# Paced gathers, and the first dense tile inside the last recurrent stretch

## The chip, the cores and the metric

The kernel runs on one core of one Trainium2 chip. The metric is device time in microseconds (us); lower is better. PE is TensorE, DVE is VectorE, ACT is ScalarE, POOL is GpSimd, and SP is SyncE, which only issues transfers here.

## The reference

It is a recommendation model for 1024 sessions, all in float32:

```python
sess = concat([emb_item[past_interactions_sess], emb_act[past_actions_sess]], axis=2)   # 1024 x 30 x 256
sess = _bigru_layer(sess, gru_wih0, gru_whh0, gru_bih0, gru_bhh0)    # two directions, H = 64
sess = _bigru_layer(sess, gru_wih1, gru_whh1, gru_bih1, gru_bhh1)
pooled_sess = max(sess, axis=1)
# a step: r, z = sigmoid(..); n = tanh(p_n + r * (h @ whh_n.T + bhh_n)); h = (1 - z) * n + z * h
x = _bn(concat([e_item, pooled, e_price, e_city, e_last, e_impidx, item_inter, item_last, pooled_sess,
                e_lci, e_lcimp, e_lii, item_lc, imp_last, e_cp]))    # 15 features of 128
h = relu(x @ w1.T + b1)                                              # 1852 units
h = _bn(concat([cont_features, h, sum_sq, sq_sum, second, sq_cont, neighbor_prices]))
h = relu(h @ w2.T + b2)                                              # 256 units
return sigmoid(h @ wout + bout)
```

`_bn` normalises each column over the batch. `pooled` is the maximum of ten gathered item rows (the past columns).

## The kernel before

**The recurrent part.** The batch is cut into two chunks of 512. Both directions of a layer sit in one tile, 64 partitions each. `ORDER` lists 120 positions q, each one step of a layer and chunk. Five stages follow:

| stage | q | what alternates |
|---|---|---|
| A | 0 to 14 | layer 0, chunk 0, alone |
| B | 15 to 44 | layer 0, chunk 0 and chunk 1 |
| C | 45 to 74 | layer 1, chunk 0 and layer 0, chunk 1 |
| D | 75 to 104 | layer 1, chunk 0 and chunk 1 |
| E (the last stretch) | 105 to 119 | layer 1, chunk 1, alone |

Each engine walks `ORDER` in its own written order. For a position PE makes the input product (`x_product`, lines 530 and 533) and the state product (`h_product`, 559 and 568). ACT makes r (736), z (738, 739) and tanh (746); DVE does lines 977 to 991 and ends with the new state h. In layer 0 the states go to memory, and SP loads them back for layer 1 (`load_x`, lines 322 and 323). The load for step S + 2 is issued once the input product of step S is done, so it is two rounds ahead; a round is two positions.

The products land in one of two sets of four PSUM banks (`bank_set`). In stages B to D the set is the chunk. In the last stretch it alternates, so the input product of q + 1 can run while the gates of q still read theirs.

**The gathers.** POOL gathers embedding rows with indirect DMAs of 128 rows, 64 KB (line 423). Session rows come first, then single features (`feature`, eight gathers each), then nine past columns (`past_column`) through a ring of four slots. DVE takes the running maximum (`past_max`) at the positions of `PAST_AT`. The features are transposed on PE at the positions of `JOB_AT`, most of them in stages C and D.

**The features in the last stretch.** ACT normalises one feature a position (`normalise_feature`, lines 768 and 771, two float32r parts), and DVE makes its low part (`feature_low`, line 1018). The session feature, the eleventh of those multiplied this way, needs the last state: its maximum, its statistics (1099) and a fold come after q = 119. Four more features are small tables, multiplied through one-hot rows (`table_product`, line 626, the DVE chain `tables`, lines 1078 to 1082, and `onehot_products`, line 640).

**The dense part.** The first layer has 15 tiles of 128 units. A tile's weights w1r are loaded by SP (409), split into a high part by ACT (`split_hi`, 753) and a low part by DVE (`split_lo`, 1013). `dense1` then runs, for each half of the batch, eleven features with three matmuls each (line 634) and three one-hot matmuls; between the halves stands the table product of the next tile, which needs that tile's weights. `dense2` (664, twelve matmuls) multiplies a normalised tile into the second layer. Its inputs, y_hi (833), y_lo (1092) and the split w2, exist once, so each waits for the product before it. PE's order before: tile 0; tile 1 with the product of the "other" rows between its halves; then `dense2` of tile m, `dense1` of tile m + 2, and so on. In a loop turn DVE does `normalise` (1048 to 1064), `second_low`, `split_lo`, `tables`.

SP's loop, quoted because of its order:

```python
sp.wait_ge(s_lo, m + 1)
sp.wait_ge(s_tp, m + 1)
sp.dma_start(w1r[:, u], d["w1"][m + 2]).then_inc(s_w1[u], 16)     # 409
sp.wait_ge(s_ylo, m + 3)                                           # 410: low part of tile m
sp.dma_start(w2r[:, u], d["w2"][:, m + 2]).then_inc(s_w2[u], 16)
```

Of the kernel before, what the change touches and what calls it, by code (L numbers as in the profile page):

```python
# [5 lines left out]
ALU = mybir.AluOpType  # L6
# [7 lines left out]
P = 128  # L14
H = 64
T = 30
# [3 lines left out]
CW = B // C  # L20
PAIRS = T // 2
NPAST = 10
FT = 15
MT = 15
# [13 lines left out]
NS = 4  # L38
FD = FT - NS
# [11 lines left out]
HALF = PAIRS  # L51
# [19 lines left out]
PAST_AT = {AT[1, 0, 7 + k]: k + 1 for k in range(NPAST - 1)}  # L71
NORM_AT = {ALONE + 1 + k: k for k in range(FD - 1)}
W_HI_AT, W_LO_AT = ALONE + FD, ALONE + FD + 1
# [8 lines left out]
def rec_kernel(nc, d, out):  # L82
# [5 lines left out]
    with ctx:  # L88
# [189 lines left out]
        def col(j):  # L278

            return ids_ok[:, j * BT:(j + 1) * BT]  # L280
# [138 lines left out]
        def _(pool):  # L419
            pool.wait_ge(s_idok, 3)  # L420

            def gather(dst, idx, table, done):
                pool.indirect_dma_start(dst, None, table,  # L423
                                        bass.IndirectOffsetOnAxis(ap=idx.bitcast(U32), axis=0)).then_inc(done, 16)
# [10 lines left out]
            def feature(slot, column, table):  # L435
                for b in range(BT):
                    gather(E[:, slot, b, :], col(column)[:, b:b + 1], d[table], s_fgath[slot])

            def past_column(k):

                pool.wait_ge(s_t, QUARTERS)
                if k > 4:
                    pool.wait_ge(s_fpool, k - 4)
                for b in range(BT):
                    gather(ring[:, k % 4, b // 4, b % 4, :], col(T + k)[:, b:b + 1], d["emb_item"], s_fring[k % 4])
# [3 lines left out]
            pool.wait_ge(s_px[0], T + 1)  # L449
# [3 lines left out]
            feature(G_LAST, T + NPAST + G_LAST, "emb_item")  # L453
            feature(G_ITEM, T + NPAST + G_ITEM, "emb_item")
# [18 lines left out]
        def _(pe):  # L473
# [109 lines left out]

            pe.wait_ge(s_start, 1)
# [34 lines left out]

            def table_product(par, w_w1, w_m1e, bank=None):  # L620

                bank = 2 * par if bank is None else bank
                pe.wait_ge(s_w1[par], w_w1)
                pe.wait_ge(s_m1e, w_m1e)
                for t in range(NS):
                    last = nc.tensor.matmul(ps[32 * t:32 * t + 32, bank, 0:P], emb_n[:, t, :], w1r[:, par, t, :],
                                            start=True, stop=True, tile_position=(0, 32 * t))
                last.then_inc(s_tp, 1)

            def feature_products(par, half, k):  # L630

                bank, cols = ps[:, 2 * par + half, :], slice(half * CW, (half + 1) * CW)
                for w, x in ((w_lo, x_hi), (w_hi, x_lo), (w_hi, x_hi)):
                    nc.tensor.matmul(bank, w[:, par, k, :], x[:, k, cols], start=(k == 0 and w is w_lo), stop=False,  # L634
                                     skip_group_check=True)

            def onehot_products(par, half):

                for part_k in range(3):
                    last = nc.tensor.matmul(ps[:, 2 * par + half, :], tab[:, par, part_k, :],  # L640
                                            feat_oh[:, half * CW:(half + 1) * CW], start=False, stop=(part_k == 2),
                                            skip_group_check=True)
                last.then_inc(s_m1, 1)

            def dense1(m, par, w_w1, w_m1e, between=None):

                pe.wait_ge(s_lo, m + 1)
                pe.wait_ge(s_tab, 5 * m + 5)
                for half in range(2):
                    for k in range(FD):  # L650
                        feature_products(par, half, k)
                    onehot_products(par, half)
                    if half == 0:
                        table_product(1 - par, w_w1, w_m1e)
                        if between is not None:
                            between()

            def dense2(n, start=False, stop=False):

                pe.wait_ge(s_ylo, n + 1)  # L660
                for w, x in ((w2_lo, y_hi), (w2_hi, y_lo), (w2_hi, y_hi)):
                    for m2 in range(2):
                        for half in range(2):
                            last = nc.tensor.matmul(ps[:, 4 + 2 * m2 + half, :], w[:, m2 * P:(m2 + 1) * P],  # L664
                                                    x[:, half * CW:(half + 1) * CW], start=(start and w is w2_lo),
                                                    stop=(stop and w is w2_hi and x is y_hi), skip_group_check=True)
                last.then_inc(s_m2, 1)

            pe.wait_ge(s_z[1], 2 * T - 1)
            pe.wait_ge(s_t2[1], 2 * T - 1)  # L670
            pe.wait_ge(s_embn, 1)
            table_product(0, 16, 2, 2)

            pe.wait_ge(s_lo, 1)
            for k in range(FD):
                pe.wait_ge(s_app, k + 1)
                for half in range(2):
                    feature_products(0, half, k)
                if k == 5:
# [12 lines left out]
            dense2(MT - 1)  # L692

            dense1(MT - 1, 0, (MT // 2 + 1) * 16, 2 * MT)
# [11 lines left out]
        def _(act):  # L706
# [67 lines left out]
            for q, (l, c, S) in enumerate(ORDER):  # L774
# [39 lines left out]
            split_hi(1, 1, 16, None)  # L814
# [51 lines left out]
        def _(dve):  # L866
# [147 lines left out]

            def feature_low(k):

                dve.wait_ge(s_xhi, k + 1)
                V.tensor_tensor(x_lo[:, k, :], XH[:, NS + k, :], x_hi[:, k, :], ALU.subtract).then_inc(s_app, 1)

            for q in range(len(ORDER)):  # L1020
# [19 lines left out]
                if q == W_LO_AT:  # L1040
                    split_lo(0, 0, None)

# [23 lines left out]
            def tables(m, par, w_m1, bank=None):  # L1066

                def step(k, ins):
                    ins.then_inc(s_tab, 1)
                    dve.wait_ge(s_tab, m * 5 + k)  # L1070
                    dve.sem_inc(s_tick_dve, 1)

                dve.wait_ge(s_tp, m + 1)
                dve.sem_inc(s_tick_dve, 1)
                if w_m1 is not None:
                    dve.wait_ge(s_m1, w_m1)
                src = ps[:, 2 * par if bank is None else bank, 0:P]
                step(1, V.tensor_copy(tab[:, par, 0, :], src))
                step(2, V.tensor_tensor(tab_rest[:, 0, :], src, tab[:, par, 0, :], ALU.subtract))
                step(3, V.tensor_copy(tab[:, par, 1, :], tab_rest[:, 0, :]))  # L1080
                step(4, V.tensor_tensor(tab_rest[:, 1, :], tab_rest[:, 0, :], tab[:, par, 1, :], ALU.subtract))
                V.tensor_copy(tab[:, par, 2, :], tab_rest[:, 1, :]).then_inc(s_tab, 1)

# [154 lines left out]
```

## Time and profile before

| | |
|---|---|
| timed runs | 1126.0, 1132.55, 1129.42 us; median 1129.42 |
| profiled execution | 1121.29 us, its span 1119.3 us |
| mean granted clock of TensorE | 0.954 |
| busy share | PE 88%, DVE 58%, ACT 43%, POOL 34% |
| chain that ended last | PE 75%, DVE 8%, DMA 6%, SP's queue 5%, ACT 4% |
| gathers in the page's list | ring x312 (a part of them session rows), 314.1 us busy, 1007 ns each |
| stage C | first input product 369.36 us, first of stage D 548.93 us |

The profile shows one execution; its times count from the first instruction. A busy PE is not a PE at full speed: the granted clock has two levels here, and matmuls at the lower one take twice as long. Idle time of an engine costs only where the chain of waits runs through it. A matmul group's start is the sound number; its end is modelled.

### The profile page before, as it was taken

Reading aid. Unit: us, or ns where it says so; the run is one execution under the profiler, and the core shown is the slowest. Engines: PE = TensorE matmul, PEld = TensorE weight load, DVE = VectorE, ACT = ScalarE, POOL = GpSimd, SP = SyncE. Lnnn points to the kernel's source line nnn. Section 1 sums busy time; section 2 is a strip of 40 time slices with the busy share of each in tenths; the row PEclk is TensorE's granted clock in tenths of the full one; section 3 lists DMA queues with packets and bytes.
Section 4 is the critical chain, followed back from the end, with each engine's and each line's share of the span. In section 5 each row is a group of like instructions: output and inputs, shape, how many; then the busy total and the mean of one; then the engine's idle time right before and its main releaser. Section 6 shows DMA issues by size and latency. Waiting matters only on the chain.

```text
span 1119.3 us, 14057 instructions
## 1 busy us (share of the span) xinstructions
PE 986.7 (88%) x5010; PEld 437.1 (39%) x5010; DVE 651.3 (58%) x1126; ACT 485.8 (43%) x695; POOL 378.8 (34%) x373
## 2 busy tenths in 40 slices
PE   1577877899999997996899999888899999999996
PEld 0122222233333222321222222222377777777774
DVE  5133233566666676674778989878874434343341
ACT  0134333455555554552455566678542112121212
POOL 6777777777772477773003000000000000000000
PEclk9988888899999998998999899989999999999998
DMA  6998899997795699999453333223202211112110
GB/s 101 97 79 100 70 70 93 77 105 121 108 104 97 109 100 139 99 95 93 134 175 107 91 99 90 82 75 89 74 9 72 80 40 60 59 40 80 40 45 0
DMA packets 46019, 95.10 MB, mean 85 GB/s; under 512 B 14542, under 2 KB 18058, under 8 KB 45964
## 3 DMA queue, kind: packets, MB, share of 16 engines
q0 software_dynamic: 11520, 23.62, 33.3%
q1 hardware_dynamic: 34444, 70.77, 20.1%
q8 instruction: 32, 0.52, 0.2%
q14 instruction: 23, 0.19, 0.1%
HBM read 77.83 MB, written 15.86 MB: 84 GB/s over the span
## 4 chain that ended last, share of the span: by engine, by line
PE 75%; DVE 8%; DMA 6%; SPq 5%; ACT 4%; issue 1%; DVEq 0%; ACTq 0%
PE ps L634 20%; PE ps L530 19%; PE ps L559 9%; PE ps L568 8%; PE ps L533 7%; DMA xs<-layer_h_T 5%; PE ps L664 4%; PE ps L487 2%; DVE r L977 2%; DVE r L980 2%; ACT r L746 2%; PE ps L640 2%; PE ps L539 2%; SPq L322 1%; SPq L323 1%
## 5 line engine op out<-in xcount | busy, mean ns | idle before, releaser
L423 POOL DMA_INDIRECT ring<-in_emb_item,ids_ok x312 | 314.1, 1007 | 103.9 <-issue 92.1
L977 DVE SCALAR_TENSOR_TENSOR r<-ps,bhh,r 128x512 f32<-128x512 f32 x120 | 90.0, 750 | 260.7 <-PE ps L568 259.0
L530 PE MATMUL ps<-XH,wx 128*64 128x512 f32 x432 | 127.0, 717 | 32.3 <-ACT XH L716 30.6
L736 ACT ACTIVATE r<-ps,brz 128x512 f32<-128x512 f32 x120 | 82.5, 687 | 167.9 <-PE ps L559 167.9
L559 PE MATMUL ps<-h,wh 64*64 64x512 f32 x928 | 131.8, 618 | 22.1 <-DVE h L991 22.1
L530 PE MATMUL ps<-xs,wx 128*64 128x512 f32 x480 | 125.1, 645 | 27.7 <-DMA xs<-layer_h_T 20.6
L634 PE MATMUL ps<-x_hi,w_lo 128*128 128x512 f32 x330 | 130.5, 395 | 0.0
L634 PE MATMUL ps<-x_hi,w_hi 128*128 128x512 f32 x330 | 128.6, 390 | 0.0
L634 PE MATMUL ps<-x_lo,w_hi 128*128 128x512 f32 x330 | 128.4, 389 | 0.0
L568 PE MATMUL ps<-h,wh 64*64 64x512 f32 x464 | 120.6, 597 | 0.0
L746 ACT ACTIVATE r<-r,bih 128x512 f32<-128x512 f32 x120 | 86.5, 721 | 40.8 <-DVE r L980 40.6
L841 ACT ACTIVATE h<-ps,b 128x512 f32<-128x512 f32 x30 | 20.5, 687 | 185.3 <-PE ps L640 185.3
L986 DVE SCALAR_TENSOR_TENSOR r<-z,r 128x512 f32<-128x512 f32 x120 | 84.2, 701 | 6.8 <-ACT r L746 6.7
L991 DVE TENSOR_TENSOR h<-zh,r 128x512 f32<-128x512 f32 x120 | 85.0, 709 | 4.1
L980 DVE TENSOR_TENSOR r<-r,ps 128x512 f32<-128x512 f32 x120 | 82.4, 687 | 4.1
L738 ACT ACTIVATE z<-ps,brz 64x512 f32<-64x512 f32 x120 | 82.2, 685 | 3.1
L739 ACT ACTIVATE z<-ps,brz 64x512 f32<-64x512 f32 x120 | 81.7, 681 | 1.5
L982 DVE TENSOR_TENSOR zh<-z,h 128x512 f32<-128x512 f32 x116 | 79.4, 684 | 0.0
L530 PEld LDWEIGHTS ps<-xs,wx 128*64 128x64 f32 x480 | 30.8, 143 | 116.1 <-issue 83.1
L716 ACT ACTIVATE XH<-ps 128x512 f32<-128x512 f32 x54 | 31.8, 588 | 95.5 <-PE ps L487 95.5
L1048 DVE BATCH_NORM_STATS2 st<-h 128x6 f32<-128x512 f32 x30 | 20.7, 691 | 86.7 <-ACT h L841 84.8
L530 PEld LDWEIGHTS ps<-XH,wx 128*64 128x64 f32 x432 | 30.1, 156 | 100.4 <-issue 63.9
(145 smaller groups left out, 1173.4 us busy)
## 6 DMA issues: line engine op xcount, KB each, us to landing
xs<-layer_h_T SPq DMA_DIRECT2D x232, 128.0 KB, 2.8
layer_h_T<-h SPq DMA_DIRECT2D x60, 256.0 KB, 7.1
w1r<-in_w SPq DMA_DIRECT2D x16, 960.0 KB, 4.9
ring<-in_emb_item,ids_ok POOLq DMA_INDIRECT x312, 7.1
act_rows<-small_ids SPq DMA_DIRECT2D x28, 128.0 KB, 8.4
w2r<-in_w SPq DMA_DIRECT2D x17, 128.0 KB, 2.2
E<-in_emb_item,ids_ok POOLq DMA_INDIRECT x32, 7.6
xs<-h SPq DMA_DIRECT2D x4, 128.0 KB, 2.6
```

What stands on the lines that cost most here:

```text
L423: pool.indirect_dma_start(dst, None, table, bass.IndirectOffsetOnAxis(ap=idx.bitcast(U32), axis=0)).then_inc(done, 16)
L530: nc.tensor.matmul(ps_rz(q, bank)[rows, :], wx[l][:, f, gate, :], x[f], start=True, stop=False, skip_group_check=True)
L559: last = nc.tensor.matmul(ps_rz(q, bank)[rows, :], wh[l][f * H:(f + 1) * H, 0, gate * H:(gate + 1) * H], old[f * H:(f + 1) * H, :], start= ...
L568: last = nc.tensor.matmul(ps[rows, PS_HN, :], wh[l][rows, 1, rows], old[rows, :], start=True, stop=True, skip_group_check=True)
L634: nc.tensor.matmul(bank, w[:, par, k, :], x[:, k, cols], start=(k == 0 and w is w_lo), stop=False, skip_group_check=True)
L736: nc.scalar.activation(r[:, c, :], ps_rz(q, 0), ACT.Sigmoid, bias=brz[:, l, 0:1]).then_inc(s_r[c], 1)
L738: nc.scalar.activation(z[0:H, c, :], swapped[H:P, :], ACT.Sigmoid, bias=brz[H:P, l, 1:2])
L746: nc.scalar.activation(n[:, c, :], r[:, c, :], ACT.Tanh, bias=bih[:, l, 2:3]).then_inc(s_n[c], 1)
L977: V.scalar_tensor_tensor(r[:, c, :], ps[:, PS_HN, :], bhh[:, l, 2:3], r[:, c, :], ALU.add, ALU.mult)\
L980: V.tensor_tensor(r[:, c, :], r[:, c, :], ps_xn(q), ALU.add).then_inc(s_t2[c], 1)
L986: V.scalar_tensor_tensor(n[:, c, :], z[:, c, :], 1.0, n[:, c, :], ALU.subtract, ALU.mult)\
L991: V.tensor_tensor(h[:, c, M % 4, :], zh[:, c, :], n[:, c, :], ALU.subtract).then_inc(s_h[c], 1)
```

## The change

- **Gathers.** The wait ahead of the city feature (for chunk 0's first input product of layer 1) goes, so city and the first past column follow at once. The last-item and item features and the nine past columns are paced: each six gathers wait for one more input product of chunk 0 in layer 1. `PAST_AT` moves the nine maxima from steps 7 to 15 to steps 6, 7, 9, 10, 11, 13, 14, 15 and 17 (stage C ends with step 14).
- **Last stretch.** `bank_set` no longer alternates; the four banks set free take tile 0. From q = 108, PE multiplies one feature of tile 0 after each state product. The weight split of tile 0 moves to the stretch's start, that of tile 1 to its end (ACT at q = 116, DVE at 117); tables(0) stand on DVE at q = 117, tables(1) at q = 119, ahead of the session statistics.
- **After it.** Tile 0's one-hot products, tile 1's first half, then the session feature of both, then tile 1's second half. The table product of tile 2 stands inside that half.
- **Dense loop.** The product of the other rows moves from tile 1 to tile 2, and `dense2` of tile m now follows `dense1` of tile m + 2. In tile 2 it stands ahead of the table product. DVE does `split_lo` and `tables` ahead of `second_low`.

The helpers of the dense part move up in the file; of the moved text only what differs is shown.

```diff
-PAST_AT = {AT[1, 0, 7 + k]: k + 1 for k in range(NPAST - 1)}
+PACE = 6
+PAST_AT = {AT[1, 0, step]: k + 1 for k, step in enumerate((6, 7, 9, 10, 11, 13, 14, 15, 17))}
-W_HI_AT, W_LO_AT = ALONE + FD, ALONE + FD + 1
+W_LO_AT = ALONE + 1
+DENSE_AT = {ALONE + 3 + k: k for k in range(FD - 1)}
+LAST = len(ORDER) - 1
...
-            return (q % 2 if q < HALF else (c if q < ALONE else (q - ALONE + 1) % 2))
+            return (q % 2 if q < HALF else c)
...
+            def pace():
+                if paced[0] % PACE == 0:
+                    pool.wait_ge(s_px[0], T + 1 + paced[0] // PACE)
+                paced[0] += 1
...
-            pool.wait_ge(s_px[0], T + 1)
             feature(G_CITY, T + NPAST + G_CITY, "emb_city")
             feature(G_POOL, T, "emb_item")
             pool.wait_ge(s_px[1], HALF + 1)
-            feature(G_LAST, T + NPAST + G_LAST, "emb_item")
-            feature(G_ITEM, T + NPAST + G_ITEM, "emb_item")
+            feature(G_LAST, T + NPAST + G_LAST, "emb_item", True)
+            feature(G_ITEM, T + NPAST + G_ITEM, "emb_item", True)
...
                     if half == 0:
-                        table_product(1 - par, w_w1, w_m1e)
                         if between is not None:
                             between()
+                        table_product(1 - par, w_w1, w_m1e)
...
+                if q in DENSE_AT:
+                    k = DENSE_AT[q]
+                    if k == 0:
+                        pe.wait_ge(s_z[0], 2 * T)
+                        pe.wait_ge(s_t2[0], 2 * T)
+                        pe.wait_ge(s_embn, 1)
+                        table_product(0, 16, 2, 2)
+                        pe.wait_ge(s_lo, 1)
+                    pe.wait_ge(s_app, k + 1)
+                    for half in range(2):
+                        feature_products(0, half, k)
+                if q == LAST - 1:
                     pe.wait_ge(s_tab, 5)
                     table_product(1, 16, 2)
+
             for half in range(2):
-                onehot_products(0, half)
-
-            pe.wait_ge(s_sum, 4)
-            dense1(1, 1, 32, 4, between=lambda: dense2(1, start=True))
+                onehot_products(0, half, False)
+            pe.wait_ge(s_lo, 2)
+            pe.wait_ge(s_tab, 10)
+            for k in range(FD - 1):
+                feature_products(1, 0, k)
+            onehot_products(1, 0, False)
+            pe.wait_ge(s_app, FD)
+            for half in range(2):
+                feature_products(0, half, FD - 1, True)
+            feature_products(1, 0, FD - 1, True)
+            pe.wait_ge(s_t1, len(ORDER))
+            for k in range(FD - 1):
+                feature_products(1, 1, k)
+                if k == FD // 2:
+                    table_product(0, 32, 4)
+            feature_products(1, 1, FD - 1)
+            onehot_products(1, 1)
+
+            dense1(2, 0, 32, 6, between=lambda: dense2(1, start=True))
             with pe.Fori(0, MT // 2 - 1) as i:
                 for u in range(2):
-                    m = i * 2 + u
-                    dense2(m + 2)
-                    dense1(m + 2, u, (i + (u + 3) // 2 + 1) * 16, m * 2 + 6)
+                    dense2(i * 2 + u + 2)
+                    dense1(i * 2 + u + 3, 1 - u, (i + (u + 4) // 2 + 1) * 16, (i * 2 + u + 3) * 2 + 2)
             dense2(MT - 1)
-
-            dense1(MT - 1, 0, (MT // 2 + 1) * 16, 2 * MT)
             dense2(MT)
             dense2(MT + 1, stop=True)
...
-                if q == W_HI_AT:
-                    split_hi(0, 0, 16, None)
+                if q == LAST - 3:
+                    split_hi(1, 1, 16, None)
                 if q == ALONE:
...
+                    split_hi(0, 0, 16, None)
...
-            split_hi(1, 1, 16, None)
...
                 if q == W_LO_AT:
                     split_lo(0, 0, None)
+                if q == LAST - 2:
+                    tables(0, 0, None, 2)
+                    split_lo(1, 1, None)
+                if q == LAST:
+                    tables(1, 1, None)
...
-            tables(0, 0, None, 2)
             feature_low(FD - 1)
             dve.wait_ge(s_rows, 1)
-            split_lo(1, 1, None)
-            tables(1, 1, None)
...
                     normalise(u, m, h1[:, u, :], bass.ds(m, 1), m * 7 + 7)
-                    second_low(m + 2, u, (i + 1) * 16, h1[:, u, :])
                     split_lo(m + 2, u, m * 2 + 2)
                     tables(m + 2, u, m * 2 + 2)
+                    second_low(m + 2, u, (i + 1) * 16, h1[:, u, :])
```

## Rows read from the trace of the kernel before

**Rows 1.** Waits of PE, 371 to 549 us: total us, times, longest.
```profile
PE ps L530 <- DMA xs<-layer_h_T: 20.6, 6, 8.8
```
**Rows 2.** Chain of waits, 480 to 515 us: start, us, what.
```profile
487.95 23.27 DMA xs<-layer_h_T
```
**Rows 3.** The page's DMA issues: count, size, us to landing.
```profile
xs<-layer_h_T SPq DMA_DIRECT2D x232, 128.0 KB, 2.8
```
**Rows 4.** Timeline of PE, stage C: start, us, line, [idle before <-releaser].
```profile
457.35 1.94 PE L530 MATMUL ps<-xs,wx 128*64 128x512 f32 x8
...
468.25 1.94 PE L530 MATMUL ps<-xs,wx 128*64 128x512 f32 x8
...
511.27 3.68 PE L530 MATMUL ps<-xs,wx 128*64 128x512 f32 x8 [8.84 <-DMA xs<-layer_h_T]
...
537.86 3.43 PE L530 MATMUL ps<-xs,wx 128*64 128x512 f32 x8 [2.60 <-DMA xs<-layer_h_T]
```
**Rows 5.** Timeline of PE around and in the last stretch.
```profile
708.33 1.09 PE L559 MATMUL ps<-h,wh 64*64 64x512 f32 x8
...
712.00 1.94 PE L530 MATMUL ps<-xs,wx 128*64 128x512 f32 x8 [1.74 <-DVE r L980]
...
714.72 1.09 PE L559 MATMUL ps<-h,wh 64*64 64x512 f32 x8
...
729.45 1.99 PE L559 MATMUL ps<-h,wh 64*64 64x512 f32 x8 [3.96 <-DVE h L991]
...
737.06 1.09 PE L559 MATMUL ps<-h,wh 64*64 64x512 f32 x8
...
801.65 1.09 PE L559 MATMUL ps<-h,wh 64*64 64x512 f32 x8 [1.27 <-DVE h L991]
```
**Rows 6.** Timeline of PE, dense part.
```profile
814.29 0.43 PE L626 MATMUL ps<-w1r,emb_n 128*32 128x128 f32 x8 [1.93 <-DVE tab L1082]
...
831.53 1.19 PE L664 MATMUL ps<-y_hi,w_lo 128*128 128x512 f32 x4
...
842.36 1.28 PE L664 MATMUL ps<-y_hi,w_lo 128*128 128x512 f32 x4
...
853.54 0.43 PE L626 MATMUL ps<-w1r,emb_n 128*32 128x128 f32 x8
...
1097.76 1.28 PE L664 MATMUL ps<-y_hi,w_lo 128*128 128x512 f32 x4
...
1104.88 2.07 PE L664 MATMUL ps<-y_hi,w_lo 128*128 128x512 f32 x4 [4.00 <-DVE w_lo L1094]
```
**Rows 7.** DMA queues, 444 to 488 us: packets, MB, share of 16 engines.
```profile
q0 software_dynamic: 911, 1.88, 77.9%
q1 hardware_dynamic: 1442, 2.62, 18.6%
```
**Rows 8.** Windows view: length, PE, PEld, DVE, ACT, POOL busy, clock, DMA share, GB/s.
```profile
345.00:361.00 16.00, 16.00 (x100) 5.37 (x98) 10.30 (x17) 8.92 (x15) 0.00 (x0) 1.00 0.30 65
```
**Rows 9.** Timeline of ACT, last stretch and dense part.
```profile
788.16 1.36 ACT L753 ACTIVATE w_hi<-w1r 128x1408 fp32r<-128x1408 f32 x1
...
834.60 1.06 ACT L833 ACTIVATE y_hi<-h 128x1024 fp32r<-128x1024 f32 x1 [1.81 <-PE ps L664]
```
**Rows 10.** Timeline of DVE, last stretch and dense part.
```profile
796.31 1.62 DVE L1013 TENSOR_TENSOR w_lo<-w1r,w_hi 128x1408 fp32r<-128x1408 f32 x1
...
808.28 1.29 DVE L1099 BATCH_NORM_STATS2 st<-XH 128x6 f32<-128x512 f32 x2
...
812.31 0.29 DVE L1078 CAST tab<-ps 128x128 bf16<-128x128 f32 x1
...
832.49 0.81 DVE L1064 TENSOR_SCALAR h<-h,fold 128x1024 f32<-128x1024 f32 x1
```
**Rows 11.** Timeline of SP's queue, dense part.
```profile
838.04 0.33 SPq L409 DMA_DIRECT2D w1r<-in_w  x1
```
**Rows 12.** Line 409, issue to landing.
```profile
DMA to landing us min/median/max: 4.6/4.8/7.1
```

More of the change, by code:

```diff
@@ L433, in _, with feature @@
                                s_gath[i % 4][f])
-            def feature(slot, column, table):
+            paced = [0]
+            def pace():
+                if paced[0] % PACE == 0:
+                    pool.wait_ge(s_px[0], T + 1 + paced[0] // PACE)
+                paced[0] += 1
+            def feature(slot, column, table, spread=False):
                 for b in range(BT):
+                    if spread:
+                        pace()
                     gather(E[:, slot, b, :], col(column)[:, b:b + 1], d[table], s_fgath[slot])
@@ L444, in past_column @@
                 for b in range(BT):
+                    pace()
                     gather(ring[:, k % 4, b // 4, b % 4, :], col(T + k)[:, b:b + 1], d["emb_item"], s_fring[k % 4])
@@ L582, in row_sums, with table_product @@
                     last.then_inc(s_rows, 1)
+            def table_product(par, w_w1, w_m1e, bank=None):
+                bank = 2 * par if bank is None else bank
+                pe.wait_ge(s_w1[par], w_w1)
+                pe.wait_ge(s_m1e, w_m1e)
+                for t in range(NS):
+                    last = nc.tensor.matmul(ps[32 * t:32 * t + 32, bank, 0:P], emb_n[:, t, :], w1r[:, par, t, :],
+                                            start=True, stop=True, tile_position=(0, 32 * t))
+                last.then_inc(s_tp, 1)
@@ new lines, in feature_products @@
+            def feature_products(par, half, k, last=False):
+                bank, cols = ps[:, 2 * par + half, :], slice(half * CW, (half + 1) * CW)
+                for w, x in ((w_lo, x_hi), (w_hi, x_lo), (w_hi, x_hi)):
+                    mm = nc.tensor.matmul(bank, w[:, par, k, :], x[:, k, cols], start=(k == 0 and w is w_lo),
+                                          stop=(last and x is x_hi and w is w_hi), skip_group_check=True)
+                if last:
+                    mm.then_inc(s_m1, 1)
@@ new lines, in onehot_products, with dense1 @@
+            def onehot_products(par, half, last=True):
+                for part_k in range(3):
+                    mm = nc.tensor.matmul(ps[:, 2 * par + half, :], tab[:, par, part_k, :],
+                                          feat_oh[:, half * CW:(half + 1) * CW], start=False,
+                                            stop=(last and part_k == 2), skip_group_check=True)
+                if last:
+                    mm.then_inc(s_m1, 1)
+            def dense1(m, par, w_w1, w_m1e, between=None):
+                pe.wait_ge(s_lo, m + 1)
+                pe.wait_ge(s_tab, 5 * m + 5)
+                for half in range(2):
+                    for k in range(FD):
+                        feature_products(par, half, k)
+                    onehot_products(par, half)
+                    if half == 0:
+                        if between is not None:
+                            between()
+                        table_product(1 - par, w_w1, w_m1e)
@@ new lines, in dense2 @@
+            def dense2(n, start=False, stop=False):
+                pe.wait_ge(s_ylo, n + 1)
+                for w, x in ((w2_lo, y_hi), (w2_hi, y_lo), (w2_hi, y_hi)):
+                    for m2 in range(2):
+                        for half in range(2):
+                            last = nc.tensor.matmul(ps[:, 4 + 2 * m2 + half, :], w[:, m2 * P:(m2 + 1) * P],
+                                                    x[:, half * CW:(half + 1) * CW], start=(start and w is w2_lo),
+                                                    stop=(stop and w is w2_hi and x is y_hi), skip_group_check=True)
+                last.then_inc(s_m2, 1)
@@ L618, in _ @@
                     transpose_quarter(*second)
[L620 to L653, printed above, removed]
-                        table_product(1 - par, w_w1, w_m1e)
-                        if between is not None:
-                            between()
@@ L658, in dense2 @@
[L658 to L679, printed above, removed]
+                if q in DENSE_AT:
[7 more added lines that the diff above has]
+                    pe.wait_ge(s_app, k + 1)
+                    for half in range(2):
+                        feature_products(0, half, k)
@@ L1064, in normalise @@
                 V.tensor_scalar(src, src, fold2[:, par, 2:3], fold2[:, par, 4:5], ALU.mult, ALU.add).then_inc(s_norm, 1)
[L1066 to L1082, printed above, removed]
             def second_low(n, slot, w_w2, src):
```

16 lines of the change are left out of this document (added).

## The prediction

> **What bounds the kernel now.** I read the waits of PE over stage C first, then the chain of waits there, then PE's timeline there and in the last stretch, then the dense part on all engines. Positions are called q (0 to 119).
>
> In stage C, PE waits 20.6 us in six waits, all for loads of layer 0's states [rows 1]. In the chain one such load takes 23.27 us [rows 2]; the usual one lands in 2.8 [rows 3]. After such a wait PE also runs slowly: the eight L530 matmuls of 1.94 us take 3.68 after 8.84 us of idleness and 3.43 after 2.60 [rows 4], which is the lower of the clock's two levels (1.2 instead of 2.4 GHz). A round (two positions) without a wait and with two feature jobs takes 468.25 - 457.35 = 10.9 us [rows 4]; without the jobs I estimate 9.6.
>
> In the last stretch (q 105 to 119) one chunk is left, and the latency of a step binds: (801.65 - 737.06)/11 = 5.87 us [rows 5]. In the dense part PE binds: thirteen tiles from 842.36 to 1097.76, 19.65 us each, without a wait [rows 6]; a tile has 84 large matmuls, so 0.234 us each with the table product.
>
> **Pacing.** From 444 to 488 us the two queues held the 16 engines for 77.9% and 18.6% [rows 7]: they are full. The gather queue moved 1.88 MB, 28.7 gathers of 64 KB, so 44 x 0.779/28.7 = 1.19 us of all engines for each; loads and stores took 44 x 0.186 = 8.2 us for 2.62 MB, 3.1 us per MB. A round loads 0.5 MB, stores 0.25 MB on average and fetches some action rows: 0.83 MB, 2.6 us. Before, 104 gathers fall into stage C: 104 x 1.19 + 15 x 2.6 = 163 us of work for a stage that PE could do in 5 x 10.9 + 10 x 9.6 = 150.5. After, the sixteen of city and first past column no longer wait for layer 1 and go out ahead of it, where the engines were busy 0.30 of the time [rows 8]; 88 stay: 144 us, 96% of the stage. POOL may issue six when chunk 0's input product of a round is done; behind that wait on POOL stand only later gathers. Checked one by one, each past column's last gather goes out two or three rounds ahead of its new maximum, and a ring slot's maximum comes before its next gather, so the changed maximum positions cost nothing. Two of the maxima now lie in stage D instead of one; DVE there has room, and PE needs that state only two positions later.
>
> Gain: the 20.6 us of waits, and an estimated 6.7 for the slow clock behind them (three longer waits at 1.5 to 2.9 each): 27.3. I take 26; the ends are 15 (half the waits come back) and 27.3.
>
> The Trainium skill ("DMA: Bandwidth & Descriptors", Queues, rings and completion order) says that each DMA engine goes round the queues that have work, packet by packet. By the packet counts of rows 7 a gather packet holds an engine 0.60 us and a load packet 0.09, so by that rule a load met by gathers is slowed some sixfold, 2.8 to about 18 us, which the 23.27 of rows 2 bears out. That speaks against a pace that only thins the gathers: a load issued two rounds (19 us) ahead would land just in time, and with a little less lead part of the waits would stay; by it the gain would lie nearer the lower end, 15.
>
> **The last stretch.** The bank set is now fixed to the chunk, so the input product of q+1 waits for the z gate and the tanh argument of q. This stands once in the trace: 708.33 (state product), 712.00 (input product, waiting for DVE r), 714.72: a step of 6.39 instead of 5.87 [rows 5]. The six feature matmuls (1.4 us) fit between the state product's end (1.9 us in) and the input product's start (3.67 in), so they cost nothing; were that cover gone, 1.4 a step.
> - The first weight split (1.36 us on ACT [rows 9]) now stands ahead of the r gate of q=106: the state for q=107 comes 1.36 later, at 730.8. The input product of 107 was done long before; now it starts 5.87 - 3.67 = 2.2 before that state, at 728.6, after 5.7 us without matmuls, so at the low clock: 2.72 + 2.6. State product 107 at 733.9 instead of 729.45. The slow step that followed it (7.61 [rows 5]) becomes 6.39. At q=108: +3.3.
> - Eleven steps at 0.52: +5.7.
> - At q=117 DVE has the maximum (0.69), tables(0) (five chained operations, 812.31 to 814.29 [rows 6, 10]: 1.98) and the second weight split (1.62 [rows 10]) behind the state; by my estimate the next r product is due 2.6 us after that state: +1.7. PE then idles some 3 us, so the last input product runs slowly: +1.7 (0 to 2.9).
> Sum +12.4 (10 to 15).
>
> **The start of the dense part.** E is the moment the last state is done; before it is 807.45, 0.83 us (the maximum and gaps) ahead of the session statistics at 808.28 [rows 10], and after it comes 12.4 later. Ten of eleven features of tile 0 (60 matmuls, 14 us) are done, but PE cannot use the time: tile 1 waits for tables(1), tile 2 for a long chain. That chain from E: maximum and tables(1), now ahead of the session statistics, 2.75 with gaps; from the statistics to the end of tile 0's normalisation it was 833.30 - 808.28 = 25.0 [rows 10], less 2.4 because ACT's and DVE's work on tile 1's weights moved away (between 1.4 and 3.6): 22.6; then the split of tile 2's weights 1.6 and tables(2) 2.0. Tile 2 starts at E + 29.0. PE's own work (tile 1, the rest of tile 0) ends about E + 26 and so hides behind it.
>
> Then a wait the trace does not show. The second layer of the other rows now runs between tile 2's halves, and the table product of tile 3 stands behind it. SP loads tile 3's weights only when tile 0's low part is made (line 410), and that needs the second layer's previous product, the one that just ran. From the start of that product to SP's issue it takes 838.04 - 831.53 = 6.5 us [rows 6, 11], to landing 4.8 more [rows 12]: 11.3, against 2.8 of matmuls. PE stands for 8.5 us, and runs slowly after. So from E: 29.0 + 8.4 (half) + 11.3 + 8.5 (half) + 5.1 of slow clock behind the two waits (2 to 6) = 62.3.
>
> In the loop the same chain starts with the second-layer product ahead of the tile: weights after 11.3, table product due after 853.54 - 842.36 = 11.18 [rows 6]. I add 0.3 a tile (0 to 0.6): 12 x (19.65 + 0.3) = 239.4. The last tile ends at E + 301.7; before at 1097.76, E + 290.3. **+11.4** (6 to 16).
>
> **The tail.** Before, the last second-layer product starts 1104.88 - 1097.76 = 7.12 us after the last tile [rows 6]. After, two of them are left to wait for each other through one buffer: product 14 starts at 0; the high part of the next input follows at 834.60 - 831.53 = 3.07 [rows 6, 9], its inputs are ready 2.7 later (the 3.44 from there to SP's issue, less two issues); product 15 from 5.8 to about 10; high part 10.3, inputs 13.0. **+6** (5 to 7.5).
>
> **Sum.** -26 + 12.4 + 11.4 + 6 = +3.8 us. The profiled execution took 1121.29, 8 us under the median and below the fastest of the three timed runs; I add the difference to the median: 1129.4 + 3.8 = 1133. If the 8 us are further waits in stage C, pacing takes up to 8 more, which the range holds.
>
> **The rivals.**
> - *Pacing is too weak* (slower). One mechanism: a gather costs so much of the engines that six in a short round are too many. It decides from (9.6 - 2.6)/6 = 1.17 us; rows 7 give 1.19, over the whole stage 96%. Against: the long rounds drain what the short ones leave. Half the waits return: +11 to 13, 1146. Chance 0.18. That all of them return, as where the loads are late for another reason than gathers: 1159, 0.04.
> - *The dense waits are cheaper* (faster). The clock stays up behind the waits of 3 us (a 1.93 us wait in rows 6 left the matmuls fast) and the weights land in 4.6: about 9 us of slow clock and 3.6 of loop go: 1120. Chance 0.17.
> - *The change does what its shape says*: PE is handed work throughout, and the 14 us show in full: -27 + 10 - 14 + 5 = -26, 1103. Against it stands the load order at line 410. Chance 0.06.
>
> **How the numbers follow.** My forecast, the two halves nearly cancelling, has 0.55; its own range is 1125 to 1142. The range reaches to 1115 and 1150, which takes in the cheaper dense part and the weak pacing, and leaves out the two ends. Half a percent (5.6 us) is about what a measurement of this kernel can tell from no change. Faster by more: most of the cheap dense part, the full gain, and a little of the forecast, 0.24. Slower by more: weak pacing, no gain, and 0.17 of the forecast, 0.39. Within: 0.37.
>
> **What would show it.** In the changed profile: no wait of PE for the state loads in stage C and a stage of about 151 us instead of 180; in the last stretch input products waiting for DVE r or ACT z and steps of 6.39; PE waiting some 5 us for tables(1) right after, then for tables(2), and once 8 us at the table product for the first-layer weights; loop tiles of 19.6 to 20.2; 13 us from the last tile to the last second-layer product. I am wrong if state loads still hold PE, if the steps stay at 5.9, or if the 8 us wait is not there.

## The result, and the profile after

The changed kernel takes **1121.75 us** (1118.95 to 1123.09), the kernel before 1129.42: a ratio of 0.9933, with a 95% interval of 0.9907 to 0.9960. It is faster by 7.7 us; I had forecast 1133, slower by 3.6. The profiled execution of after took 1121.75 us, its span 1120.0. That of before took 1121.29, span 1119.3: laid side by side, the two profiles differ by 0.7 us, the medians by 7.7. In parts, in us:

| part | before | after | difference | forecast |
|---|---|---|---|---|
| start to the first input product of stage C | 369.36 | 371.24 | +1.9 | 0 |
| stage C | 179.57 | 153.22 | -26.3 | -26 |
| stage D (to the input product of q 105) | 163.07 | 161.95 | -1.1 | 0 |
| from there to the last state product | 89.65 | 99.34 | +9.7 | +12.4 |
| to the end of the last tile | 296.11 | 306.16 | +10.0 | +11.4 |
| last tile to last second-layer product | 7.12 | 12.91 | +5.8 | +6 |
| the rest | 14.4 | 15.2 | +0.8 | 0 |

Together that is the 0.7 us by which the spans differ, within rounding. (The forecasts are the prediction's terms; a 0 stands where it had none.)

The waits of PE over the whole execution after (line <- what it waited for: total us, times, longest):

```profile
PE ps L543 <- DVE r L1009: 15.6, 10, 5.5
PE ps L603 <- DMA w1r<-in_w: 14.9, 10, 8.2
PE ps L611 <- DVE tab L1060: 6.6, 2, 5.2
PE ps L644 <- DVE w_lo L1128: 5.5, 2, 2.7
...
PE ps L603 <- ACT h L870: 2.3, 1, 2.3
...
PE ps L543 <- DMA xs<-layer_h_T: 1.1, 1, 1.1
```

Of the 20.6 us for state loads [rows 1], 1.1 are left. What is new stands above it: input products that wait for the r product, the loads of w1r, the tables, and the tail. The same places in PE's timeline after (start, us, line, in brackets the idle time and its releaser):

```profile
371.24 2.84 PE L543 MATMUL ps<-xs,wx 128*64 128x512 f32 x8 [2.66 <-ACT xs L789]
...
524.46 1.94 PE L543 MATMUL ps<-xs,wx 128*64 128x512 f32 x8
...
686.41 1.94 PE L543 MATMUL ps<-xs,wx 128*64 128x512 f32 x8 [1.74 <-DVE r L1009]
...
702.93 3.68 PE L543 MATMUL ps<-xs,wx 128*64 128x512 f32 x8 [5.46 <-DVE r L1009]
...
713.87 1.09 PE L572 MATMUL ps<-h,wh 64*64 64x512 f32 x8
...
720.41 1.09 PE L572 MATMUL ps<-h,wh 64*64 64x512 f32 x8
...
777.99 1.09 PE L572 MATMUL ps<-h,wh 64*64 64x512 f32 x8
...
783.02 1.94 PE L543 MATMUL ps<-xs,wx 128*64 128x512 f32 x8 [2.58 <-DVE r L1009]
...
785.75 1.09 PE L572 MATMUL ps<-h,wh 64*64 64x512 f32 x8
...
794.26 0.77 PE L611 MATMUL ps<-x_hi,w_lo 128*128 128x512 f32 x1 [5.18 <-DVE tab L1060]
...
820.23 0.47 PE L611 MATMUL ps<-x_hi,w_lo 128*128 128x512 f32 x1 [1.44 <-DVE tab L1060]
...
828.30 1.28 PE L644 MATMUL ps<-y_hi,w_lo 128*128 128x512 f32 x4
...
839.65 0.66 PE L603 MATMUL ps<-w1r,emb_n 128*32 128x128 f32 x8 [8.23 <-DMA w1r<-in_w]
...
849.71 1.28 PE L644 MATMUL ps<-y_hi,w_lo 128*128 128x512 f32 x4
...
862.30 0.43 PE L603 MATMUL ps<-w1r,emb_n 128*32 128x128 f32 x8 [1.54 <-DMA w1r<-in_w]
...
1091.91 1.28 PE L644 MATMUL ps<-y_hi,w_lo 128*128 128x512 f32 x4
1097.77 1.20 PE L644 MATMUL ps<-y_hi,w_lo 128*128 128x512 f32 x4 [2.74 <-DVE w_lo L1128]
1104.82 1.19 PE L644 MATMUL ps<-y_hi,w_lo 128*128 128x512 f32 x4 [2.74 <-DVE w_lo L1128]
```

Read from the top: stage C from 371.24 to 524.46; the input product of q 107 that waits 5.46 us and runs slowly; nine steps from 720.41 to 777.99, 6.40 us each, against 5.87 [rows 5]; the waits for tables(1) and, at tile 2, tables(2); the table product of tile 3, 8.23 us late; the two second-layer products of the tail. SP's queue gives that load's issue:

```profile
834.90 0.33 SPq L412 DMA_DIRECT2D w1r<-in_w  x1
```

That is 6.6 us after the second-layer product of 828.30, as in the loop before [rows 6, 11].

### The profile page after: what moved, and what is told of

The parts are those of the page before. It is cut to its first block, busy times and chain, and to the rows that moved or that the text cites. A ratio compares the mean times of both kernels' runs of the same rounds, so it can differ in the third digit from the quotient of the medians.

```text
span 1120.0 us, 14044 instructions
## 1 busy us (share of the span) xinstructions
PE 987.1 (88%) x4995; PEld 440.1 (39%) x5010; DVE 650.4 (58%) x1126; ACT 483.6 (43%) x695; POOL 380.0 (34%) x373
## 4 chain that ended last, share of the span: by engine, by line
PE 74%; DVE 8%; DMA 7%; ACT 5%; issue 3%; SPq 2%; DVEq 0%; ACTq 0%
PE ps L543 22%; PE ps L611 12%; PE ps L572 10%; PE ps L546 9%; PE ps L581 9%; DMA w1r<-in_w 4%; PE ps L644 4%; PE ps L500 2%; DVE r L1006 2%; DVE r L1009 2%; PE ps L552 2%; DMA xs<-layer_h_T 1%; ACT y_hi L862 1%; PE ps L557 1%; ACT r L775 1%
## 5 line engine op out<-in xcount | busy, mean ns | idle before, releaser
L543 PE MATMUL ps<-xs,wx 128*64 128x512 f32 x480 | 121.8, 629 | 21.0 <-DVE r L1009 13.9
L611 PE MATMUL ps<-x_hi,w_lo 128*128 128x512 f32 x330 | 133.8, 405 | 6.6 <-DVE tab L1060 6.6
L572 PE MATMUL ps<-h,wh 64*64 64x512 f32 x928 | 129.8, 609 | 3.3 <-DVE h L1020 3.3
L581 PE MATMUL ps<-h,wh 64*64 64x512 f32 x464 | 119.2, 591 | 0.0
L862 ACT ACTIVATE y_hi<-h 128x1024 fp32r<-128x1024 f32 x15 | 15.9, 1060 | 153.5 <-PE ps L644 153.5
L611 PEld LDWEIGHTS ps<-x_hi,w_lo 128*128 128x128 f32 x330 | 63.2, 192 | 30.8 <-issue 10.9
L543 PEld LDWEIGHTS ps<-XH,wx 128*64 128x64 f32 x432 | 29.8, 154 | 99.5 <-issue 63.0
```

The lines of the kernel that those rows point to most:

```text
L543: nc.tensor.matmul(ps_rz(q, bank)[rows, :], wx[l][:, f, gate, :], x[f], start=True, stop=False, skip_group_check=True)
L572: last = nc.tensor.matmul(ps_rz(q, bank)[rows, :], wh[l][f * H:(f + 1) * H, 0, gate * H:(gate + 1) * H], old[f * H:(f + 1) * H, :], start= ...
L581: last = nc.tensor.matmul(ps[rows, PS_HN, :], wh[l][rows, 1, rows], old[rows, :], start=True, stop=True, skip_group_check=True)
L611: mm = nc.tensor.matmul(bank, w[:, par, k, :], x[:, k, cols], start=(k == 0 and w is w_lo), stop=(last and x is x_hi and w is w_hi), skip_ ...
```

## The experiments

My theory was that pacing gives back all of the waits, that the dense part costs what the timeline shows, and that the error is the price of the waits on the chip where the timed runs were made. The rivals were that the dense part is cheaper than its profile, and that the gathers' gain comes from elsewhere. The runs fell on two chips; on one the kernel before took 1129.41 us, on the other 1118.46 and 1120.53. All ratios are to the kernel before on the same chip. The chips were used at different times, so "chip" below may stand for the time as well.

### The two halves alone, on the chip of 1129 us

The kernel before again:

> The kernel before, unchanged, profiled once more. Theory 1 (executions of the kernel before differ by how long PE waits for state loads in stage C, and the execution profiled first waited less than most): stage C is longer than 179.6 us by about as much as the time lies above 1121 us, so about 187 us at 1129. Rival (the 8 us lie elsewhere): stage C stays at 179.6 within 1.5 us whatever the time.

Measured: 1129.79, ratio 0.9999 (0.9977 to 1.0021). Its profiled execution (1126.71 us), though, is unlike that of before: span 1124.8, and stage C takes 188.44 us, 8.9 more. Stage D goes the other way, 158.62 us against 163.07, so that the spans differ by 5.5. The theory expected a longer stage C, the rival 179.6 within 1.5 us; the rival is out. The first input products of stages C and D, the waits of PE in stage C, and the gather queue from 371 to 520 us (packets, MB, share of 16 engines):

```profile
368.81 2.84 PE L530 MATMUL ps<-xs,wx 128*64 128x512 f32 x8 [2.66 <-ACT xs L760]
...
557.25 1.94 PE L530 MATMUL ps<-xs,wx 128*64 128x512 f32 x8
```

```profile
PE ps L530 <- DMA xs<-layer_h_T: 29.9, 5, 15.1
```
```profile
q0 software_dynamic: 3015, 6.21, 74.2%
```

The gathers' half alone, on the kernel before:

```diff
+PACE = 6
+PAST_AT = {AT[1, 0, step]: k + 1 for k, step in enumerate((6, 7, 9, 10, 11, 13, 14, 15, 17))}
...
-            pool.wait_ge(s_px[0], T + 1)
             feature(G_CITY, T + NPAST + G_CITY, "emb_city")
...
+                    pace()
```

> Only the gathers' part of the change (early city and first past column, six in a round, new maximum positions); the dense part as before. Theory 1: the whole wait goes, 26 us as in the profiled execution and about 8 more at the median: 1095 us, and the times spread less than those of the kernel before. Rival: 26 us at the median, 1103 us.

Measured: **1092.96**, ratio 0.9664 (0.9642 to 0.9686), 36.4 us less. That is near the theory's 1095 and not the rival's 1103. Stage C takes 152.82, and of its waits this is left:

```profile
369.26 2.84 PE L541 MATMUL ps<-xs,wx 128*64 128x512 f32 x8 [2.66 <-ACT xs L771]
...
522.08 1.94 PE L541 MATMUL ps<-xs,wx 128*64 128x512 f32 x8
```

```profile
PE ps L541 <- DMA xs<-layer_h_T: 0.7, 1, 0.7
```

The dense half alone (the changed kernel with the gathers and `PAST_AT` of before):

```diff
-PACE = 6
-PAST_AT = {AT[1, 0, step]: k + 1 for k, step in enumerate((6, 7, 9, 10, 11, 13, 14, 15, 17))}
+PAST_AT = {AT[1, 0, 7 + k]: k + 1 for k in range(NPAST - 1)}
...
+            pool.wait_ge(s_px[0], T + 1)
             feature(G_CITY, T + NPAST + G_CITY, "emb_city")
...
-                    pace()
```

> Only the dense part of the change; the gathers as before. Theory 1: the sum of what the two profiles show in the last stretch (+9.7), the dense part (+10.4) and the tail (+5.5), 26 us: 1155 us, slower than before. Rival: the dense part costs less at the median, 18 us, so that the two parts still add up to the measured change: 1147 us.

Measured: 1153.95, ratio 1.0224 (1.0194 to 1.0254), 24.5 us more; stage C takes 188.48, with these waits:

```profile
PE ps L532 <- DMA xs<-layer_h_T: 28.2, 5, 14.4
```

That is the theory's 1155 and not the rival's 1147. So the dense half costs 5.3 less than the prediction's 29.8, and pacing gives ten more than its 26. The gain of 36.4 is nearly all the stage's, 188.44 - 152.82 = 35.6.

### The load order of the first-layer weights

The changed kernel, but SP loads w2 of a tile one tile later, so that a w1r load stands behind no low part of y:

```diff
-                    sp.wait_ge(s_ylo, m + 3)
-                    sp.dma_start(w2r[:, u], d["w2"][:, m + 2]).then_inc(s_w2[u], 16)
+                sp.wait_ge(s_ylo, m + 2)
+                sp.dma_start(w2r[:, 1 - u], d["w2"][:, m + 1]).then_inc(s_w2[1 - u], 16)
```

> The changed kernel; in SP's loop the second-layer weights are loaded one tile later, so that a tile's first-layer weights no longer wait behind the low part of an earlier tile. If that order is what holds PE at the table products, 14.9 us of waits shrink to about 2.6 (tile 1's relu still holds the first one) and some 2 us of slow clock go: about 1107 us. If the weights are late for another reason (transfer time), the waits stay and the time is 1122 us.

Measured: 1106.31, ratio 0.9790 (0.9767 to 0.9813), 15.4 less than the changed kernel's 1121.75. Waits of PE from 760 us on, and the table product of tile 3 in the timeline:

```profile
PE ps L620 <- DVE tab L1069: 8.1, 2, 5.2
PE ps L653 <- DVE w_lo L1137: 5.5, 2, 2.7
PE ps L612 <- ACT h L879: 5.0, 2, 2.6
```
```profile
831.77 0.43 PE L612 MATMUL ps<-w1r,emb_n 128*32 128x128 f32 x8 [2.39 <-ACT h L879]
```

I had expected 1107. No wait for w1r is left; the table product waits 2.39 us for the relu of tile 1, whose bank it takes, where it waited 8.23 for the weights. The order at SP was the cost. Of the 14.9 us of waits, 2.7 go back to the relu and 1.5 to the tables; that leaves 10.7. From the last state product to the end of the last tile it is 292.26 us instead of 306.16, 13.9 less: the 10.7 and some 3 more, of which the matmuls at the lower clock behind the 8.23 are part (L603 takes 0.66 there, 0.43 later). The rest of the 15.4 lies in other stages, which the change does not touch (up to stage D 4.3 less, the last stretch 2.3 more).

### The chip of 1119 us, and the halves again

Kernel before, kernel after, and each half, unchanged:

> The kernel before, a third profile. If waits for state loads make its executions differ, waits and length of stage C go with the time again: about 30 us and 188 us at 1127 to 1130, 20 us and 180 us at 1121.

> The changed kernel, timed once more. In the calls so far the kernel before took 1129.4 us on one chip and 1118.5 on another, while its part without waits in stage C should be the same on both. If those waits alone make the difference, the changed kernel takes 1119 to 1123 us on any chip: faster by 0.7% where the kernel before takes 1129, no faster or a little slower (ratio 1.000 to 1.004) where it takes 1118. Rival (the second chip is faster in all): the ratio is 0.993 on any chip.

> As e2. If only the waits in stage C differ between chips: 1091 to 1094 us on any chip, 36 us under the kernel before where that takes 1129, 25 where it takes 1118. Rival: ratio 0.966 on any chip.

> As e3. The dense part holds no gather and should cost the same on any chip: 24 to 29 us over the kernel before.

| | chip of 1129 us | interval | chip of 1119 us | interval |
|---|---|---|---|---|
| gathers alone | 1092.96, -36.4 | 0.9642 to 0.9686 | 1096.88, -23.7 | 0.9757 to 0.9826 |
| dense part alone | 1153.95, +24.5 | 1.0194 to 1.0254 | 1144.47, +23.9 | 1.0186 to 1.0264 |
| both | 1121.75, -7.7 | 0.9907 to 0.9960 | 1117.89, -2.6 | 0.9952 to 0.9996 |
| stage C, gathers unpaced | 188.44, 188.48 | | 180.79, 178.29 | |
| stage C, gathers paced | 152.82 | | 152.03, 152.03 | |

(The row "both" has its first value from the runs of the kernel after; the chip of that first comparison is not recorded, and it is put there by its time of before, 1129.42.) The dense part costs the same on both (I had expected 24 to 29); the gathers' half does not, as stage C without pacing differs by 8 to 10 us. The rival, one ratio on any chip, is out for both repeated kernels: 0.966 lies outside 0.9757 to 0.9826, and 0.993 outside 0.9952 to 0.9996. My own numbers missed too, by less: 1091 to 1094 us for the gathers alone, and for the changed kernel 1119 to 1123 with a ratio of 1.000 to 1.004. On the chip of 1119 us stage C gives 28.8 in the profiles and the spans only 23.3; the rest is lost in steps of 1 to 2 us at the start, in stage D, in the dense part and at the end. In the third execution of before (1119.98 us, as expected with about 180 us of stage C and 20 of waits), waits in stage C and the gather queue from 371 to 520 us:

```profile
PE ps L530 <- DMA xs<-layer_h_T: 19.6, 5, 9.9
```
```profile
q0 software_dynamic: 3107, 6.40, 72.1%
```

A gather here holds the engines for 149 x 0.721 / (6.40 / 0.0655) = 1.10 us; on the other chip (74.2%, 6.21 MB) 1.17. Over 104 gathers that is 7 us of the 8 to 10 by which the stages differ. The same working for the dense half alone gives 1.10 and 1.15, 5 us. That the price of a gather makes the difference is argued by this sum and by no run. Loads and stores cost the same on both, 3.3 us a MB. With pacing the stage is PE's, and the difference does not reach it. The medians of the paced kernels still differ by 4 us between the chips, once up and once down; for the gathers alone the profiles place it in stage D (160.32 and 163.17) and in one step of the last stretch (5.87 and 7.21).

### Which part of the gathers' half

All on the chip of 1119 us, on the gathers' half alone. Sixteen gathers early but no pace:

```diff
-PACE = 6
+PACE = 1000
```

> As e2, but only the first of the paced gathers waits: the sixteen early gathers stay early, the other 88 go out as fast as POOL issues them. If the rate decides (7.1 gathers a round ask 11 us of the engines' 9.6), waits for state loads of 10 to 25 us return, stage C takes 163 to 178 us and the time is 1105 to 1120 us. If the total work decides (144 us in a stage of 150), the waits stay under 5 us, stage C under 158, and the time is about 1096 us.

The pace, but the sixteen wait for layer 1 again:

```diff
+            pool.wait_ge(s_px[0], T + 1)
             feature(G_CITY, T + NPAST + G_CITY, "emb_city")
```

> As e2, but city and the first past column wait again for chunk 0's first input product of layer 1; the pace stays. These sixteen go out unpaced inside stage C and the paced ones then lag behind their marks and catch up, so POOL issues at its own rate for most of the stage: waits of 15 us or more, 1110 us or above. Rival: the pace alone is enough: 1094 us.

Measured: early without pace 1098.71, ratio 0.9826 (0.9812 to 0.9840), stage C 160.41; pace without early 1103.72, ratio 0.9883 (0.9861 to 0.9905), stage C 160.66. The waits for state loads of the one and the other:

```profile
PE ps L541 <- DMA xs<-layer_h_T: 5.4, 1, 5.4
```
```profile
PE ps L542 <- DMA xs<-layer_h_T: 6.5, 2, 5.5
```

Either alone takes the stage from about 180 to 160; both are needed for 152. In the time, pace adds only 1.8 us to the early gathers (1098.71 to 1096.88; 3.9 by the ratios, whose intervals overlap), and the early gathers 6.8 to the pace (10 by the ratios; the two times of before on this chip differ by 2). Neither theory held for both runs. If the total of the work counts, the first should have taken 1096 us, nearly right, and the second 1110 or more, too much. If the rate counts, the first should have taken 1105 or more, too much, and the second 1094, too little. Each half does most of it alone; what they give is not a sum.

### The bank set alone

```diff
-            return (q % 2 if q < HALF else (c if q < ALONE else (q - ALONE + 1) % 2))
+            return (q % 2 if q < HALF else c)
```

> As e2, with the bank set of the last stretch fixed to the chunk and nothing else of the dense part: the input product of a step can no longer run ahead. My account: steps of 6.39 instead of 5.87 us, eleven of them +5.7, and some 2 us at the stretch's start where the input product comes late and at the slow clock: 1100 us. Rival: the product was hidden anyway: 1093 us.

Measured: 1102.97, ratio 0.9867 (0.9851 to 0.9882), 6.1 over the gathers' half alone on that chip (8.5 by the ratios), near my 1100 and not the rival's 1093; in the profiles the last stretch (state product 105 to 119) takes 94.45 instead of 86.51. Three lines of its timeline show the price at the start:

```profile
690.84 1.94 PE L541 MATMUL ps<-xs,wx 128*64 128x512 f32 x8 [1.73 <-DVE r L991]
...
699.70 3.68 PE L541 MATMUL ps<-xs,wx 128*64 128x512 f32 x8 [4.20 <-DVE r L991]
...
708.54 1.94 PE L541 MATMUL ps<-xs,wx 128*64 128x512 f32 x8 [1.74 <-DVE r L991]
```

Every input product now waits for r, and the one of q 107 also runs at the lower clock. Steps 108 to 119 take 70.36 us instead of 64.57 for the same kernel with alternating banks: 5.8 over eleven steps. So most of what the last stretch lost is the bank set, the room for tile 0, and not tile 0's matmuls.

## Why the prediction was wrong

**The failed step is the last of the sum**: "I add the difference to the median". The -26 was worked out from one execution with 20.6 us of waits and a stage C of 179.6 us, and the median it was added to belongs to executions in which, as far as the chip of 1129 us shows, the waits are 28 to 30 and that stage takes 188. There the gain is 36.4, not 26. That turned the forecast "slower" into a measured "faster". I saw the 8 us, named what they could be, and left them in the range instead of in the sum. With 8 more off, the sum is -4 and the time 1125; what is left to 1121.75 is the dense half, forecast at 29.8 and measured at 24.5 alone and 25.5 in the profiles (9.7 + 10.0 + 5.8). Shown is that stage C carries the difference, by the four unpaced runs: 188.4 us where before takes 1129, 178 to 181 where it takes 1119. On which chip the profiled execution of before ran is open; its 179.6 us are those of the faster one. That of after fits the slower one, by its price of a gather (1.04 below; 1.03 and 1.05 in the other paced profiles there, 0.93 to 0.96 on the faster chip). The medians of the halves don't add exactly either (-36.4 + 24.5 = -11.9 against -7.7; -23.7 + 23.9 = +0.2 against -2.6), and the two misses have opposite signs.

**Pacing, in the profile**: forecast -26, a stage of about 151; -26.3 and 153.2, with 1.1 of state waits left. The bound of 15, half the waits back, did not come. The price of a gather, 1.19 us of the engines, was read as one number for the kernel, from a crowded stretch. From 371 to 520 us it is 1.12 in that same trace, and it falls when the gathers are thinned: in the changed kernel to 149 x 0.579 / (5.45 / 0.0655) = 1.04.

```profile
q0 software_dynamic: 2644, 5.45, 57.9%
q1 hardware_dynamic: 6313, 12.51, 28.2%
```

The two queues hold the engines for 86% there, not the 96% of the prediction. The Trainium skill ("DMA: Bandwidth & Descriptors", Queues, rings and completion order) has each DMA engine going round the queues that have work, packet by packet, from which I argued that thinning the gathers leaves part of the waits. The trace agrees that loads met by gathers are slowed: over stage C the median load, where its landing is recorded, takes 8.2 us before and still 5.7 after, against 2.8 over the whole page. But two rounds (19 us) ahead that is early enough. The pace without the early gathers left 6.5 us of waits, with the sixteen still unpaced inside the stage; with them moved ahead too, no wait to speak of remained.

**The last stretch**: forecast +12.4, +9.7. To state product 108 it is 27.46 from the input product of 105 against 25.06: +2.4, where I had +3.3. The input product of 107 did wait, 5.46 us against 5.7, and ran at 3.68. Ten steps from 108 to 118 cost +5.4. The last step, 7.76 against 5.87, is +1.9; the DVE work at q 117 does that, as forecast (+1.7). The slow last input product (+1.7) is not there: it ran in 1.94 after 2.58 us without matmuls, in both profiles of the changed kernel. In both profiles of the dense half alone and in the version with the free w1r loads the same wait was followed by one of 3.4 to 3.6. The dense half alone (chip of 1129 us), then the free loads:

```profile
814.52 3.55 PE L532 MATMUL ps<-xs,wx 128*64 128x512 f32 x8 [2.58 <-DVE r L998]
```
```profile
779.51 3.42 PE L552 MATMUL ps<-xs,wx 128*64 128x512 f32 x8 [2.58 <-DVE r L1018]
```

In the dense half alone the last stretch cost 101.98 - 89.65 = 12.3, the forecast. So the term has two values, and I took one; what decides between them is not shown.

**The dense start and the loop**: forecast +11.4, +10.0. E is 791.55; tile 2 starts at E + 28.7 (29.0), the wait for tables(1) is 5.18 (about 5), the table product of tile 3 waits 8.23 us (8.5). The last tile ends at E + 300.4 (301.7). That this is so close is partly luck, as two misses offset each other. Up to the second-layer product behind tile 2 (849.71) it is 58.2 us, not 62.3: the slow clock behind the two waits was put at 5.1 and cost some 1.6 (the second half of tile 2 took 10.06 instead of 8.5). The twelve loop tiles take 242.2, not 239.4: nine more waits for w1r, up to 1.54. The wait the trace of before did not show was read correctly from SP's order, and the run with that order changed confirms the cause.

**The tail**: +5.8 against +6.

**The rivals.** Pacing was not too weak. "The dense waits are cheaper" was priced at 1120, close to the measured time, but its mechanism holds only in part. The clock cost some 5 us less than in my sum (3.5 behind the waits of the dense start, 1.7 at the last input product), not 9; the weights landed no earlier (11.35 us from the second-layer product, forecast 11.3), and the loop's waits grew: all the waits for w1r come to 14.9 us. What brought the median there is stage C. That the change does what its shape says, with 14 us of matmuls showing in full, fell to the load order I had set against it: 60 matmuls are done early, and PE then stands for tables(1), for w1r and in the tail.

**The best version** is the gathers' half alone: 1092.96 and 1096.88, faster than both kernels. With the free w1r loads the whole change comes to 1106.31. What still separates it from 1092.96 is, in the profiles, the last stretch (13.7 us more, most of it the bank set) and the tail (6.1 more); the way between them, the wait for tables(1) included, is 5.4 shorter. A dense part without these wasn't tried.

## What to carry to other kernels

Before a difference read from one profiled execution is added to a median, see whether the profiled execution is like the timed ones; where it lies outside them, ask which stage could hold the difference, and whether the change acts on that stage. A stage bound by transfers carries the spread of the transfers, and a change that takes it off that bound is worth more where it is slow. Work that is handed to an idle engine early is worth only what the first wait behind it leaves: here one order of loads on a queue cost 15 us, as much as the 14 us of matmuls moved.

## What the runs showed of the hardware

**VectorE waits while POOL computes.** In stage D POOL multiplies pairs of features in four operations of 2.8 to 2.9 us, and three of VectorE's own on 128 x 512 beside them take three to four times as long. POOL and VectorE in before (the second line gives the duration of one in ns, then the first and last start):

```profile
605.34 11.18 POOL L462 TENSOR_TENSOR XH<-XH 128x1024 f32<-128x1024 f32 x4 [89.97 <-ACT XH L723]
L462 POOL TENSOR_TENSOR XH<-XH x4: 2785/2812/2903, 605.3 to 613.7; 128x1024 f32<-128x1024 f32 x4
```
```profile
605.33 0.69 DVE L991 TENSOR_TENSOR h<-zh,r 128x512 f32<-128x512 f32 x1
...
607.99 0.80 DVE L982 TENSOR_TENSOR zh<-z,h 128x512 f32<-128x512 f32 x1
608.72 2.84 DVE L946 TENSOR_TENSOR XH<-XH,h 128x512 f32<-128x512 f32 x1
611.48 0.68 DVE L957 BATCH_NORM_STATS2 st<-XH 128x6 f32<-128x512 f32 x1
612.08 2.25 DVE L986 SCALAR_TENSOR_TENSOR r<-z,r 128x512 f32<-128x512 f32 x1
614.36 2.71 DVE L991 TENSOR_TENSOR h<-zh,r 128x512 f32<-128x512 f32 x1
```

The state at L991 takes 2.71 us instead of 0.69, and PE waits 3.33 for it. The statistics, with one input, take 0.68 as ever. The Trainium skill ("GPSIMD Engine Reference", Specifications) has the two engines share their ways into SBUF, with contention for VectorE's instructions that read two inputs there; the trace agrees. The ends tell how. POOL's four operations end at 608.25, 611.01, 613.78 and 616.53, and VectorE's four with two inputs in SBUF (lines 982, 946, 986 and 991) at 608.80, 611.56, 614.33 and 617.07, each 0.55 us later. So each seems to wait until the POOL operation under way is done, and then to run; the one at L982 had little left to wait. The profile of after and two more of the kernel before show the same 0.55.

**The same wait, two clocks.** Behind that wait the next matmuls ran at the lower clock in one execution and at the higher in another. PE's timeline of after, and of a second execution of the same kernel:

```profile
592.66 1.09 PE L572 MATMUL ps<-h,wh 64*64 64x512 f32 x8 [3.33 <-DVE h L1020]
```
```profile
590.34 1.98 PE L572 MATMUL ps<-h,wh 64*64 64x512 f32 x8 [3.32 <-DVE h L1020]
```

The same eight matmuls take 1.09 us or 1.98. Stage D took 161.95 and 163.16 in these two, and 163.07, 158.62 and 161.82 in the three profiles of the kernel before: a spread between executions of the same code that a sum of parts can't resolve.

**Gathers cost differently on two chips, and with what is around them.** Unpaced, a gather holds all engines for 1.10 us on the chip of 1119 us and for 1.15 to 1.17 on the other; paced, for 0.93 to 0.96 and 1.03 to 1.05, all from 371 to 520 us, with the loads alike. Stage C of the kernel before goes with it, 180 and 188 us.
